# Dense units reordered beside attention, weight pieces on other engines, and the last output projection by groups of heads

**Profiler page.** The page is one execution under the profiler, slowest core; times in us unless marked ns, Lnnn a source line. Parts: engine busy times, 40 slices in busy tenths (PEclk is TensorE's granted clock), DMA queues, the critical chain, the costliest instruction groups (busy, mean ns, idle before and its releaser), DMA issues.

```text
span 1380.5 us, 19945 instructions
## 1 busy us (share of the span) xinstructions
PE 1242.8 (90%) x6720; PEld 691.0 (50%) x6720; DVE 891.3 (65%) x1308; ACT 670.4 (49%) x1389; POOL 510.9 (37%) x766
## 2 busy tenths in 40 slices
PE   6899999997988999889989899988899999989857
PEld 5555555553544544445445555444455555444445
DVE  5766757564855687557867678765686686677023
ACT  3265656544544565446654444434456456444513
POOL 1243513167411433134402467223454434343330
PEclk9899999997999999999999999899889989897978
DMA  6755564663335433464334744335733632541030
GB/s 208 231 151 184 162 191 127 210 188 93 95 101 154 144 83 80 125 188 113 94 80 116 208 110 110 71 93 141 189 99 69 169 76 64 133 117 42 26 114 31
DMA packets 139760, 171.91 MB, mean 125 GB/s; under 512 B 31220, under 2 KB 65652, under 8 KB 139660
## 3 DMA queue, kind: packets, MB, share of 16 engines
q1 hardware_dynamic: 139660, 170.64, 44.9%
HBM read 92.94 MB, written 76.55 MB: 123 GB/s over the span
## 4 chain that ended last, share of the span: by engine, by line
PE 65%; POOL 10%; DVE 7%; issue 7%; DMA 5%; ACT 4%; SPq 2%; POOLq 0%; DVEq 0%; ACTq 0%
PE st L1062 12%; PE o L1079 12%; PE d L77 8%; PE s L1049 7%; PE d L78 6%; PE d L79 6%; DMA tmp<-recs_dram 3%; ACT probs L953 2%; DVE row_max L793 2%; PE s L1089 2%; POOL xT_lo L671 2%; POOL stage_lo L660 2%; POOL probs L725 2%; PE d L1148 1%; POOL tmp L666 1%
## 5 line engine op out<-in xcount | busy, mean ns | idle before, releaser
L953 ACT ACTIVATE probs<-st 128x512 f32<-128x512 f32 (+3 forms) x1024 | 480.7, 518 | 500.6 <-PE st L1062 498.6
L793 DVE TENSOR_REDUCE row_max<-s 128x2 f32<-128x1024 f32 (+3 forms) x512 | 518.3, 1019 | 73.9 <-PE s L1049 64.6
L1049 PE MATMUL s<-k_rows,q_rows 48*128 48x512 f32 (+3 forms) x1024 | 358.5, 431 | 36.9 <-DVE row_max L793 21.2
L1062 PE MATMUL st<-q_rows,k_rows 50*128 50x512 f32 (+3 forms) x1024 | 363.9, 426 | 10.5 <-ACT probs L953 5.9
L1062 PEld LDWEIGHTS st<-q_rows,k_rows 50*128 50x128 f32 x1024 | 167.1, 193 | 292.1 <-ACT probs L953 167.7
L1079 PE MATMUL o<-probs,v_all 128*17 128x512 f32 (+3 forms) x2048 | 240.0, 542 | 19.4 <-POOL probs L725 19.2
L1049 PEld LDWEIGHTS s<-k_rows,q_rows 48*128 48x128 f32 x1024 | 162.3, 192 | 73.4 <-issue 40.5
L791 DVE TENSOR_TENSOR s<-s,const 128x256 f32<-128x256 f32 x256 | 109.2, 427 | 117.9 <-PE s L1049 116.9
L77 PE MATMUL d<-w_hi,xT_hi 128*128 128x512 f32 x264 | 116.9, 443 | 3.8 <-issue 3.4
L77 PE MATMUL d<-xT_hi,w_hi 128*128 128x512 f32 x200 | 88.4, 442 | 26.5 <-DVE tmp L844 22.6
L78 PE MATMUL d<-w_lo,xT_hi 128*128 128x512 f32 x264 | 107.9, 409 | 0.0
(11 more groups left out here) (176 smaller groups left out, 1624.2 us busy)
## 6 DMA issues: line engine op xcount, KB each, us to landing
q_rows<-qk_parts SPq DMA_DIRECT2D x128, 192.0 KB, 3.6
k_rows<-qk_parts SPq DMA_DIRECT2D x128, 192.0 KB, 4.5
qk_parts<-stage_hi SPq DMA_DIRECT2D x32, 512.0 KB, 2.8
qk_parts<-stage_lo SPq DMA_DIRECT2D x64, 256.0 KB, 3.7
att_dram<-o_rows SPq DMA_DIRECT2D x64, 256.0 KB, 2.9
qk_parts<-stage_hi SPq DMA_DIRECT2D x64, 256.0 KB, 3.6
xa<-in_L_attn_x SPq DMA_DIRECT2D x32, 256.0 KB, 4.5
tmp<-att_dram SPq DMA_DIRECT2D x32, 256.0 KB
```

The source lines that it names most:

```text
L793: dve.reduce_max(row_max[:, v % 2, qt, first:first + 2], scores(layer, i)[:, :, 0:n], AX_X)\
L953: act.activation(probs[:, i % 2, h, q0:T], st_bank[h % 2][:, q0:T], ACT.Exp, scale=SCALE)\
L1049: mm = pe.matmul(scores(layer, i)[:, odd, 0:n], q_rows[at:at + QK_ROWS, v % 3, pair, qt * P:(qt + 1) * P], k_rows[at:at + QK_ROWS, v % 3, ...
L1062: pe.matmul(st_bank[h % 2][:, q0:T], k_rows[at:at + MAX_ROWS, v % 3, h // 2, k * P:(k + 1) * P], q_rows[at:at + MAX_ROWS, v % 3, h // 2, q ...
```

**Old kernel.**

- median of the runs: 1373.8 us (1363.51 to 1374.29)
- profiled execution: 1382.26 us, span 1380.5 us
- PE busy: 1242.8 us, 90%
- DVE busy: 891.3 us, 65%
- ACT busy: 670.4 us, 49%
- POOL busy: 510.9 us, 37%
- mean granted TensorE clock: 0.932 of full speed

**Computes.**

```python
x = x + attn0(layernorm(x))   # softmax(q k^T / sqrt(16)) v, with biases, no mask
x = x + ffn0(layernorm(x))    # x @ W.T + bias, W = scale * (code - 128), dequantized by blocks of 32
x = x + attn1(layernorm(x))   # wq, wk, wv, rotary on q and k, causal mask, wo
x = x + ffn1(layernorm(x))    # three sign matrices (+1 or -1): relu, relu, last; scales s0, s1, s2
```

**Modification.** Four parts. In the second layer's projections a V unit stands behind each pair of Q or K units, and the shares of the later stages are 8, 8, 8, 8, 8, 9 instead of 7, 7, 7, 7, 6.5, 5 (layer 0's last post stage keeps 7). The twelve pieces of wq, wk, wv are split into high and low parts by ScalarE and VectorE instead of GpSimd. GpSimd's mask comes ahead of its low parts and attended values. The last stage starts at step 257 instead of 266; it loads the attention values by groups of heads (one group for all 512 tokens), so that three of four k-steps of each O unit need only the first three groups, and it uses all eight banks.

```diff
-PRE1 = [("T", 0), ("T", 1), ("T", 2), ("T", 3), ("Q", 0), ("Q", 1), ("K", 0), ("K", 1), ("V", 0),
-        ("Q", 2), ("Q", 3), ("K", 2), ("K", 3), ("V", 1), ("V", 2), ("V", 3)]
-MIXED1 = [("T", 0), ("T", 1), ("V", 0), ("T", 2), ("V", 1), ("T", 3), ("Q", 0), ("Q", 1), ("K", 0), ("K", 1),
-          ("Q", 2), ("Q", 3), ("K", 2), ("K", 3), ("V", 2), ("V", 3)]
+PRE1 = [("T", 0), ("T", 1), ("T", 2), ("T", 3), ("Q", 0), ("Q", 1), ("V", 0), ("K", 0), ("K", 1),
+        ("V", 1), ("Q", 2), ("Q", 3), ("V", 2), ("K", 2), ("K", 3), ("V", 3)]
...
+LAST1 = [("O", 0), ("O", 1), ("O", 2), ("O", 3), ("T", 0), ("T", 1), ("T", 2), ("T", 3)] + BEHIND1
...
-    (POST0, 0, 1, 1, 77, 0), (PRE1, 1, 1, 0, 89, 0),
-    (POST0, 0, 2, 1, 106, 0), (PRE1, 1, 2, 0, 118, 7),
-    (POST0, 0, 3, 1, 138, 7), (MIXED1, 1, 3, 0, 138, 7),
-    (POST1, 1, 0, 1, 170, 7), (POST1, 1, 1, 1, 202, 6.5), (POST1, 1, 2, 1, 234, 5),
-    (POST1, 1, 3, 1, STEPS + 10, 0),
+    (POST0, 0, 1, 1, 79, 0), (PRE1, 1, 1, 0, 91, 0),
+    (POST0, 0, 2, 1, 110, 0), (PRE1, 1, 2, 0, 122, 8),
+    (POST0, 0, 3, 1, 138, 7), (PRE1, 1, 3, 0, 138, 8),
+    (POST1, 1, 0, 1, 170, 8), (POST1, 1, 1, 1, 202, 8), (POST1, 1, 2, 1, 234, 9),
+    (LAST1, 1, 3, 1, STEPS + 1, 0),
...
+AHEAD_BANKS, BEHIND_BANKS = (0, 1, 2, 3), (0, 4, 5, 6, 1, 2, 3, 7)
...
+            if stage == len(STAGES) - 1 and kind == "O":
+                units.append(Unit(kind, layer, b, n, first + n, first + QT + n, len(units), BEHIND_BANKS[n],
+                                  on_bank.get(BEHIND_BANKS[n], -1), stage))
+                chunks[first + n].append((len(units) - 1, 0, KT - 1))
+                chunks[first + QT + n].append((len(units) - 1, KT - 1, KT))
...
+BY_GROUP = ((LAST - 7, LAST - 5, LAST - 3), (LAST - 6, LAST - 4, LAST - 2), (LAST - 2, LAST - 1, LAST - 1),
+            (LAST + 3, LAST + 3, LAST + 3))
...
+                def w1_low(i):
+                    src, hi, lo = qkv_piece(i)
+                    dve.wait_ge(w1_hi, made(i))
+                    dve.tensor_tensor(lo, src, hi, ALU.subtract).then_inc(w1_lo, 1)
...
+                def w1_high(i):
+                    src, hi, _ = qkv_piece(i)
...
+                    act.activation(hi, src, ACT.Copy).then_inc(w1_hi, 1)
...
                         for k in range(begin, end):
+                            if n == 0 and by_group(u):
+                                pe.wait_ge(at_low, order_of("O", FIND[u.stage, "O", 0]) + k + 1)
```

GpSimd's order within a step:

```diff
-                        if u.kind == "O" and attended_ahead(u) == 1:
-                            attended(u)
-                        if u.kind == "O" and attended_ahead(u) == 2:
-                            attended_low(u)
-                    for u in pairs:
-                        low_of_turned(u, 0)
                     if STEPS // 2 <= s < STEPS:
                         mask(s)
                     for u in pairs:
+                        low_of_turned(u, 0)
                         low_of_turned(u, 1)
...
-                    if s in PIECE_AT:
+                    if s in PIECE_AT and PIECES[PIECE_AT[s]][0] != "qkv":
                         piece(PIECE_AT[s])
```

More of the change, by code:

```diff
@@ L101 @@
          ("Q", 2), ("K", 2), ("Q", 3), ("K", 3), ("V", 0), ("V", 1), ("V", 2), ("V", 3)]
-PRE1 = [("T", 0), ("T", 1), ("T", 2), ("T", 3), ("Q", 0), ("Q", 1), ("K", 0), ("K", 1), ("V", 0),
-        ("Q", 2), ("Q", 3), ("K", 2), ("K", 3), ("V", 1), ("V", 2), ("V", 3)]
-MIXED1 = [("T", 0), ("T", 1), ("V", 0), ("T", 2), ("V", 1), ("T", 3), ("Q", 0), ("Q", 1), ("K", 0), ("K", 1),
-          ("Q", 2), ("Q", 3), ("K", 2), ("K", 3), ("V", 2), ("V", 3)]
+PRE1 = [("T", 0), ("T", 1), ("T", 2), ("T", 3), ("Q", 0), ("Q", 1), ("V", 0), ("K", 0), ("K", 1),
+        ("V", 1), ("Q", 2), ("Q", 3), ("V", 2), ("K", 2), ("K", 3), ("V", 3)]
 POST0 = [("O", 0), ("O", 1), ("O", 2), ("T", 0), ("O", 3), ("T", 1), ("F", 0), ("T", 2), ("F", 1),
          ("T", 3), ("F", 2), ("F", 3)]
-POST1 = ([("O", 0), ("O", 1), ("O", 2), ("T", 0), ("O", 3), ("T", 1), ("T", 2), ("T", 3)]
-         + [("H", n) for n in range(8)] + [("Y", n) for n in range(4)])
+BEHIND1 = [("H", n) for n in range(8)] + [("Y", n) for n in range(4)]
+POST1 = [("O", 0), ("O", 1), ("O", 2), ("T", 0), ("O", 3), ("T", 1), ("T", 2), ("T", 3)] + BEHIND1
+LAST1 = [("O", 0), ("O", 1), ("O", 2), ("O", 3), ("T", 0), ("T", 1), ("T", 2), ("T", 3)] + BEHIND1
 STAGES = (
@@ L150, in list_units @@
         for kind, n in plan:
+            if stage == len(STAGES) - 1 and kind == "O":
[3 more added lines that the diff above has]
+                chunks[first + QT + n].append((len(units) - 1, KT - 1, KT))
+                on_bank[BEHIND_BANKS[n]] = len(units) - 1
+                ends[stage, kind, n] = first + QT + n
+                s, turn = first + 2 * QT - 1, QT
+                continue
             start = max(s, first_slot(ends, stage, kind, n))
@@ L164, in list_units @@
             else:
-                bank, turn = turn % SIDE_BANKS, turn + 1
+                side = AHEAD_BANKS if s < 0 else BEHIND_BANKS
+                bank, turn = side[turn % len(side)], turn + 1
             start, done, size = s, 0, PASSES[kind] // KT
@@ L212 @@
 PIECES = ([("ow", 0, k, 3 + 2 * k) for k in range(KT)] + [("ffn", 1, k, 12 + 4 * k) for k in range(KT)]
-          + [("qkv", n, k, 43 + KT * n + k) for n in range(3) for k in range(KT)])
-PIECES += [("wo", 0, k, UNITS[FIND[PLACE[0, B - 1, 1], "O", QT - 1]].end + 1 + 2 * k) for k in range(KT)]
+          + [("qkv", n, k, 43 + KT * n + k if n < 2 else 52 + 2 * k) for n in range(3) for k in range(KT)])
+PIECES += [("wo", 0, k, UNITS[FIND[PLACE[0, B - 1, 1], "F", QT - 1]].end + 1 + 2 * k) for k in range(KT)]
 PIECES += [("sign", n, k, UNITS[FIND[PLACE[1, B - 1, 0], "V", QT - 1]].end + 1 + KT * n + k)
@@ L230, in loads_until, with by_group, attended_at @@
     return sum(s[3] or s[1] == 0 for s in STAGES[:stage + 1])
[L233 to L240, removed]
+def by_group(u):
+    return u.stage == len(STAGES) - 1
+LAST = STAGES[-1][4]
+BY_GROUP = ((LAST - 7, LAST - 5, LAST - 3), (LAST - 6, LAST - 4, LAST - 2), (LAST - 2, LAST - 1, LAST - 1),
+            (LAST + 3, LAST + 3, LAST + 3))
+def attended_at(u):
+    if by_group(u):
+        return BY_GROUP[u.n]
+    times = u.slot - (1 if u.slot < CAUSAL else 2)
+    return times - (2 if u.n < 2 else 1), times, u.slot - 1
+LOADED_AT, TIMES_AT, SPLIT_AT = defaultdict(list), defaultdict(list), defaultdict(list)
+for _u in UNITS:
+    if _u.kind == "O":
+        for _slots, _at in zip((LOADED_AT, TIMES_AT, SPLIT_AT), attended_at(_u)):
+            _slots[_at].append(_u)
 TURNS = [u for u in UNITS if u.kind == "T"]
@@ L267, in stats_ahead, with made @@
     return 2 if STAGES[u.stage][3] else 3
+def made(i):
+    return sum((p[0] == "qkv") == (PIECES[i][0] == "qkv") for p in PIECES[:i + 1])
 def pieces_until(name, n=None):
-    return max(i for i, p in enumerate(PIECES) if p[0] == name and n in (None, p[1])) + 1
+    return made(max(i for i, p in enumerate(PIECES) if p[0] == name and n in (None, p[1])))
 def freed(idx):
@@ L290, in raw_slots, with steps_until @@
     return own, [sum(r in at(j) for j in range(i)) + (1 if r in at(i) else 0) for r in own]
+def steps_until(i):
+    return sum({"sign": 0, "qkv": 0, "ffn": 3}.get(p[0], 1) for p in PIECES[:i + 1])
 def last_piece(i):
@@ L303, in build @@
     rec_dram = nc.dram_tensor("recs_dram", [2, B, 8, QT, KT, P], F32, kind="Internal").ap()
+    att_by_group = att_dram[1, B - 1].rearrange("h e q g t -> h e (q g t)").rearrange("h e (g t) -> h e g t", g=KT)
+    rec_by_group = rec_dram[1, B - 1].rearrange("h q g t -> h (q g t)").rearrange("h (g t) -> h g t", g=KT)
     x1_dram = nc.dram_tensor("x1_dram", [B, T, C], F32, kind="Internal").ap()
@@ L352, in build @@
         o_bank, d_bank = bank("o"), bank("d")
-        dense_bank = [d_bank, st_bank[0], st_bank[1], o_bank, s_banks[:, 3, :]]
+        dense_bank = [d_bank, st_bank[0], st_bank[1], o_bank] + [s_banks[:, k, :] for k in (3, 0, 1, 2)]
         const_in, bias_in, angles_in, vb_in = sem("const_in"), sem("bias_in"), sem("angles_in"), sem("vb_in")
@@ L381, in wait_normed, with wait_made, wait_raw, qkv_piece @@
             eng.wait_ge(xn_dve if by_vector(u) else xn_pool, normed(u))
+        def wait_made(eng, i):
+            eng.wait_ge(w1_lo if PIECES[i][0] == "qkv" else pieces, made(i))
+        def wait_raw(eng, i):
+            here, uses = raw_slots(i)
+            for r, count in zip(here, uses):
+                if PIECES[i][0] != "ffn" or r == 0:
+                    loads = count if r == 0 else count - sum(p[0] == "ffn" for p in PIECES[:i])
+                    eng.wait_ge(raw_in[r], 16 * loads)
+        def qkv_piece(i):
+            _, n, k, _ = PIECES[i]
+            src, hi, lo = raw[:, raw_slots(i)[0][0], :], w_hi[:, n, k, :], w_lo[:, n, k, :]
+            if n < 2:
+                src = src.rearrange("p (h i e) -> p e h i", i=8, e=2)
+                hi, lo = (w.rearrange("p (e h i) -> p e h i", i=8, e=2) for w in (hi, lo))
```

(89 more changed lines are left out.)

10 lines of the change are left out of this document (5 added, 5 removed).

**After the run.** Change in run time: -4.2%.

The changed kernel takes 1312.8 us (median of four runs, 1310.83 to 1316.1) against 1373.9 us: a ratio of 0.9575, 95% interval 0.9526 to 0.9624. That is 61 us less; forecast were 1340 us, and at the least 1318.

A forecast was written before the change was run, and what follows sets the result against it. TensorE, busy 90% of the span, was taken as the bound, through its stalls and its clock then. The terms 15 + 8 + 4 + 4 + 3 = 34 us gave 1340 us, range 1318 to 1362 us.

The forecast's parts named there:

- the V units' gain of 23 us: First layer's attention: about 15 of 22.6 us of TensorE's rotary-product waits come back, plus perhaps 8 us of clock.
- 8 us of clock: Stretches with a rotary stall ran at granted clock 0.89 instead of 1.00; ending that gives back perhaps 8 us.
- a stall costs more than its length: First layer's attention: three or four stretches with a stall also lose about 3 us each by a lower clock.
- The wrong sign: the end: Output projection and last dense stage: 18 us less behind the attention, 12 to 22 us more in it, some 3 net.
- The small parts: Weight pieces leaving GpSimd: 6 us less 2 for VectorE subtractions; zeroing first: about 4 us off 17.5 us of waits.
- What is left, counted with 8 us: The terms besides V units and end: 4 us for weight pieces off GpSimd and 4 us for zeroing first.

**Why the prediction was wrong, and where it was right.**

**The main cause.** The largest cause of the 61 us that the runs show is the V units (four k-steps of the value projection each) that now stand between pairs of Q or K units. With that part alone the kernel took 1334.7 us against 1379.0 us beside it, 44 us less, and VectorE's waits for GpSimd's low parts of the rotary pair before fell from 54.0 us in ten waits to 11.2 us in four. With only that order undone in the changed kernel it took 1340.3 us, some 19 us more than the changed kernel by the ratios. So the part is worth 19 to 44 us, depending on what else is in place. That V units also change the clock in the attention's last quads (a quad is four steps; the clock was 0.82 before, 1.00 with them alone) was seen in one profile each, and is not shown to be their doing.

**The step that failed: the V units' gain of 23 us.** The prediction took TensorE's waits for the rotary product, 22.6 us, as the whole cost, and expected 15 of them back and 8 us of clock. They were four long stalls of 5.4 to 5.5 us and two of 0.4. Three more of the same origin (4.52, 5.25 and 5.03 us, in the second layer) stood in the list as waits for row maxima, because the maxima stood behind the blocked product in VectorE's queue: at 955.66 us the product started after 5.83 us of idle time, at 956.87 the work on the maxima. The waits of VectorE itself for GpSimd's low parts, 54.0 us, held both kinds. As the last part put in, the order is worth about what was forecast; there the second layer's waits for maxima come to 5.5 us and none is over 2.6 us.

**Right in kind: a stall costs more than its length.** The quads with the four first-layer stalls took 30.1, 28.9, 28.7 and 29.4 us before and 22.1, 22.4, 21.4 and 22.0 us after: 7.3 us each for 5.4 us of standing still. The rest is the clock. In the kernel before, around the stall of 591.9 to 597.3 us (stretch, length, busy us and instructions of TensorE, its weight loads, VectorE, ScalarE and GpSimd, then granted clock, DMA share, GB/s):

```profile
591.50:594.50 3.00, 0.36 (x4) 0.00 (x0) 0.00 (x0) 2.12 (x4) 1.17 (x1) 0.98 0.64 222
594.50:597.50 3.00, 0.24 (x1) 0.24 (x2) 1.58 (x3) 0.00 (x0) 1.31 (x2) 0.50 0.56 163
597.50:600.50 3.00, 3.00 (x8) 2.32 (x9) 1.97 (x2) 0.00 (x0) 0.88 (x3) 0.50 0.93 286
600.50:603.50 3.00, 3.00 (x18) 1.38 (x16) 0.63 (x1) 0.94 (x2) 0.80 (x1) 0.88 0.21 75
```

The granted clock fell to 0.50, the 1.2 GHz level, while TensorE stood still, and stayed there for some 4 us of work, in which matmuls of 512 columns started every 0.43 us instead of every 0.23. The Trainium skill, "TensorE: Matmul & The Clock Gate", section "HAM oscillation — how this bites in real kernels", describes this pattern for a loop that waits for DMAs; the trace agrees, with VectorE as what is waited for. The prediction's 3 us for each stall's clock were 1.9.

**The wrong sign: the end.** The prediction gave the changed end, last stage by groups of heads and larger shares before it, 3 us of net gain: 18 us won behind the attention, 15 lost in it. The first was right: 79.3 us became 62.0. The second was too small. With the old end put back into the changed kernel it took 1300.2 us beside 1379.0, a ratio of 0.9433 against 0.9575, so the changed end costs some 19 us by the times. In the traces 28 us are lost in the last nineteen quads of the attention and 16.5 won behind it, 11 us net; the other 7 us lie ahead, where both kernels do the same work. The loss has two terms. 66 matmuls are moved: 36 into thirteen quads that take 7.9 us longer, 30 into the last six; at 0.23 us each that is 8 and 7 us. But the last six took 86.4 us with the old end and 106.4 with the new, and most of that is the clock, 0.98 in the one stretch and 0.88 in the other. Two spells at half clock stand in the changed kernel's six quads, with TensorE busy 92 and 99% of them:

```profile
1148.80:1159.00 10.20, 9.42 (x37) 4.57 (x30) 6.61 (x11) 4.03 (x9) 6.50 (x10) 0.50 0.41 128
1189.80:1203.50 13.70, 13.53 (x53) 7.58 (x52) 7.50 (x13) 4.29 (x11) 2.46 (x7) 0.50 0.23 59
```

They are 24 us at half speed, so 12 us of work. With only the last stage put back and the larger shares kept, those six quads took 106.7 us, so the price comes with the shares. In the comparison of before and after this hardly shows (104.2 against 106.4 us), because the kernel before ran these quads at a granted clock of 0.82.

**The small parts.** Moving the weight pieces off GpSimd and putting its mask first were given 4 us each. Undone one at a time they change nothing measurable: 1312.5 and 1312.7 us beside 1374.3, ratios of 0.9545 and 0.9553 with intervals that end at 0.9606 and 0.9605, so that 4 us each are neither shown nor excluded. In the trace two quads with pieces of the second layer's weights, near 300 to 350 us, took 54.0 us before, 42.9 in the changed kernel and 46.3 with the pieces back on GpSimd. The 6.5 us that stay won belong to the second of them, and the traces point to a detail that the prediction left out, though no run undid it alone: four of the pieces were spread over more steps. Before, the load of such a piece stood up to 10.4 us in SyncE's queue until GpSimd had freed its buffer, and held up the loads of attention rows behind it, for which TensorE waited 3.23 us. Yet all parts but the end together gave 1300.2 us, 34 us less than the V units alone. Of these, 14 us lie in the quads of the pieces, 9 in the fourteen quads of 662 to 906 us, 5 in the next thirteen; how the last two divide among order and shares is open, since the parts were undone only one at a time.

**The sum.** 34 us were forecast and 61 measured. The V units were forecast too low by up to 21 us and the end too high by 14 to 22. What is left, counted with 8 us, brought about 34, and of that only the 14 us in the quads of the pieces have a cause that the traces show, and only in part.

**What to carry to other kernels.**

A wait is listed under the instruction that came last, and on an engine that works in order this can be innocent: before pricing a stall, look at the waiting engine's own idle time and add up all waits with the same releaser, here GpSimd's low parts. Work that is moved into a hole is free only if the place it leaves, or the place it comes to, isn't the busy one; here filling the hole behind the attention won 16.5 us and pushing the earlier work forward cost 28. Where two units share a staging tile, an independent unit between them does the work of another buffer: here it took VectorE's waits from 54.0 to 11.2 us. And a load that waits for its buffer holds up every load behind it in the same queue, so work that frees such buffers should not be bunched.

The chain that held the tile is GpSimd's: two low parts (a value minus its high part) of 1.28 us each, where VectorE takes 0.68 us for a difference of two tiles of the same size. The Trainium skill, "GPSIMD Engine Reference", section "Elementwise — side-by-side cycle accounting", puts an add of two tensors of 2048 elements at 1.96 times VectorE's time; the trace agrees with 1.88.

**What the runs showed of the hardware.**

The granted clock also fell without a long stall. In the changed kernel TensorE was 98% busy from 828 to 836 us, and its longest wait in the two us after was 0.81 us; then about 20 us ran at half clock:

```profile
828.00:836.00 8.00, 7.84 (x54) 4.71 (x52) 6.40 (x12) 3.78 (x11) 2.98 (x8) 1.00 0.18 60
836.00:844.00 8.00, 6.71 (x38) 3.28 (x36) 7.86 (x15) 5.17 (x11) 5.19 (x8) 0.64 0.74 201
844.00:852.00 8.00, 6.46 (x33) 2.75 (x26) 5.59 (x10) 2.40 (x6) 4.94 (x8) 0.50 0.12 34
852.00:860.00 8.00, 7.83 (x33) 4.83 (x31) 3.11 (x5) 2.08 (x6) 3.50 (x4) 0.58 0.50 116
```

Four such spells, from 760, 838, 937 and 988 us, are in the changed kernel, and similar ones in the kernels with one part put back. In each stands a quad with few matmuls: 70, 87, 79 and 86, where the quad before it has 97 to 103. It is the same with the two shorter spells of the last six quads, which hold 88, 109, 90, 106, 92 and 61 matmuls with the larger shares (spells in the first and the third) and 94, 97, 91, 90, 78 and 66 with the old end (one spell, 3.4 us long). What brings them on wasn't tried, and a quad with few matmuls is not enough: one of 85, at 1076 us in the changed kernel with the old order of units, ran at 1.00. They make the second layer's attention hard to forecast: in the first layer from 372.7 to 666.7 us the mean granted clock rose from 0.96 to 0.98 with the stalls gone, in the second layer's first half it stayed at 0.92 to 0.93 although the stalls were gone there too.
